# Banded attention scores in a small vision tower: the mask added behind the scores, at the images' seams

## The edit

The attention entries no longer begin with the mask matmul. The score matmul of the first image opens the accumulation in each head's partitions, and after the sixteen score matmuls one matmul adds the mask in 63 columns: nine groups of seven columns, at a distance of 37. A group is the last three keys of an image, its zero key, and the first three keys of the next image. The scores move up by four columns in the bank, so that the first and the last group have room. The tile `band` (37 columns) gives way to `edges` (7 columns), which GpSimd fills with two copies instead of one. Two matmuls of 384 columns write zeros into the two score banks at the start, behind the warm-up. The expert layer's entries keep their mask matmul.

```diff
+EDGE = TOK - 1 - WINDOW_SIDE
+FIRST = EDGE + 1
...
-        band = sb("band", [128, KEYS], BF16)
+        edges = sb("edges", [128, FIRST + EDGE], BF16)
...
-            return score[n % 2][:, 0:GI * KEYS].rearrange("p (i t) -> p i t", t=KEYS), width
+            return score[n % 2][:, FIRST:FIRST + GI * KEYS].rearrange("p (i t) -> p i t", t=KEYS), width
...
-            pool.memset(band[:], 0.0).then_inc(zeroed, 1)
+            pool.memset(edges[:], 0.0).then_inc(zeroed, 1)
...
-            nc.gpsimd.tensor_copy(band[:, 0:TOK], bfc[:, 128:128 + TOK]).then_inc(band_s, 1)
+            nc.gpsimd.tensor_copy(edges[:, 0:EDGE], bfc[:, 128 + TOK - EDGE:128 + TOK]).then_inc(band_s, 1)
+            nc.gpsimd.tensor_copy(edges[:, FIRST:FIRST + EDGE], bfc[:, 128:128 + EDGE]).then_inc(band_s, 1)
...
+            for b in score:
+                nc.tensor.matmul(b[:, 0:384], zeros[:, 0:128], zeros[:, 0:128].unsqueeze(1).broadcast_to([128, 3, 128]),
+                                 start=True, stop=True)
...
-                    idn, mask = ident_bf, band[:] if kind == "attn" else causal_bf
-
-                nc.tensor.matmul(s[:, :, 0:width], idn, mask.unsqueeze(1).broadcast_to([128, GI, width]), start=True,
-                                 stop=False, skip_group_check=True)
+                    idn, mask = ident_bf, causal_bf
+
+                if kind != "attn":
+                    nc.tensor.matmul(s[:, :, 0:width], idn, mask.unsqueeze(1).broadcast_to([128, GI, width]), start=True,
+                                     stop=False, skip_group_check=True)
...
-                                               start=False, stop=True, skip_group_check=True)
+                                               start=(kind == "attn" and im == 0), stop=True, skip_group_check=True)
+                if kind == "attn":
+                    seams = score[n % 2][:, 0:(GI + 1) * KEYS].rearrange("p (i t) -> p i t", t=KEYS)[:, :, 0:FIRST + EDGE]
+                    ins = nc.tensor.matmul(seams, ident_bf, edges[:].unsqueeze(1).broadcast_to([128, GI + 1, FIRST + EDGE]),
+                                           start=False, stop=True, skip_group_check=True)
```

More of the change, by code:

```diff
@@ L892, in scores @@
                     pe.wait_ge(ld_const, 32)
-                    pe.wait_ge(band_s, 1)
+                    pe.wait_ge(band_s, 2)
                 if n >= 2:
```

## The computation

```python
k_win = k_pad[:, idx]                      # 65 keys around each query, zeros outside the image
v_win = v_pad[:, idx]
score = jnp.einsum('blhd,blwhd->blhw', q, k_win) / jnp.sqrt(HEAD_DIM)
weights = jax.nn.softmax(score, axis=-1)
out = jnp.einsum('blhw,blwhd->blhd', weights, v_win)
```

## Baseline

| | before |
|---|---|
| time, median of 3 runs | 121.96 us (lowest 121.11, highest 561.58) |
| time of the profiled execution | 121.46 us |
| its span | 119.7 us |
| TensorE matmuls busy | 109.4 us, 91% of the span |
| VectorE busy | 76.8 us, 64% |
| ScalarE busy | 71.4 us, 60% |
| GpSimd busy | 21.5 us, 18% |
| share of the chain that ended last | TensorE 66%, VectorE 16%, ScalarE 5% |
| mean granted TensorE clock | 0.997 |

### One profiled run, no edit

How to read it: one execution, slowest core, us unless ns; L and a number is a source line. 1 busy time by engine, 2 the same in 40 slices (tenths; PEclk the granted TensorE clock), 3 DMA queues, 4 the chain that set the end, 5 groups by cost and what they waited for, 6 DMA issues and landing times.

```text
span 119.7 us, 3567 instructions
## 1 busy us (share of the span) xinstructions
PE 109.4 (91%) x1411; PEld 97.0 (81%) x1411; DVE 76.8 (64%) x232; ACT 71.4 (60%) x196; POOL 21.5 (18%) x32
## 2 busy tenths in 40 slices
PE   6979999999999999999999899999868999897940
PEld 4769998987799888889998899899767898795930
DVE  0467848730582844593876776876847678998581
ACT  4469855459938758654458666652364485447450
POOL 6003614471400910000007900000000000000000
PEclk9999999999999999999999999999999999999998
DMA  3999999100000000000000000000000000000102
GB/s 92 255 362 404 416 424 398 43 0 5 3 0 5 3 0 0 5 0 5 0 5 0 0 0 5 0 5 0 0 3 0 8 0 5 0 5 0 54 20 74
DMA packets 3675, 7.80 MB, mean 65 GB/s; under 512 B 844, under 2 KB 1996, under 8 KB 3532
## 3 DMA queue, kind: packets, MB, share of 16 engines
q1 hardware_dynamic: 3660, 7.59, 17.6%
HBM read 7.14 MB, written 0.44 MB: 63 GB/s over the span
## 4 chain that ended last, share of the span: by engine, by line
PE 66%; DVE 16%; ACT 5%; issue 5%; DMA 4%; SPq 2%; DVEq 0%; ACTq 0%
PE proj L846 10%; PE score L913 8%; PE outp L944 6%; PE outp L813 4%; PE proj L831 4%; DMA x_f<-x_t 4%; PE trans L923 4%; PE proj L835 3%; PE proj L832 3%; PE score L813 3%; PE proj L838 3%; PE proj L839 3%; PE score L902 2%; PE proj L969 2%; DVE ln_st L670 2%
## 5 line engine op out<-in xcount | busy, mean ns | idle before, releaser
L478 ACT ACTIVATE pt_t<-trans,image_t 108x216 f32<-108x216 f32 (+1 forms) x48 | 16.5, 419 | 2.3 <-PE trans L923 2.3
L469 ACT ACTIVATE score<-d_t 128x296 f32<-128x296 f32 (+1 forms) x16 | 6.7, 418 | 10.8 <-DVE d_t L635 10.7
L913 PEld LDWEIGHTS score<-k_t,q_t 64*36 64x36 f32 x480 | 10.3, 111 | 3.1 <-issue 1.4
L913 PE MATMUL score<-k_t,q_t 64*36 64x37 f32 (+1 forms) x480 | 12.1, 196 | 0.1
L644 DVE TENSOR_REDUCE sm_t<-score 128x8 f32<-128x288 f32 x16 | 7.2, 449 | 7.6 <-ACT score L469 7.5
L632 DVE TENSOR_REDUCE mx_t<-score 128x8 f32<-128x296 f32 (+1 forms) x16 | 7.3, 456 | 4.5 <-PE score L913 4.4
L969 PE MATMUL proj<-wo_hi,x_hi 128*108 128x192 f32 (+1 forms) x36 | 9.5, 264 | 0.0
L971 PE MATMUL proj<-wo_lo,x_hi 128*108 128x192 f32 (+1 forms) x36 | 9.2, 256 | 0.0
L974 PE MATMUL proj<-wo_hi,x_lo 128*108 128x192 f32 (+1 forms) x36 | 9.2, 256 | 0.0
L444 ACT ACTIVATE q_t<-proj 128x288 f32<-128x288 f32 x12 | 4.9, 410 | 6.5 <-PE proj L839 6.3
L499 ACT ACTIVATE ln_ln<-ln_mv,const 108x1 f32<-108x1 f32 (+1 forms) x12 | 3.5, 294 | 8.6 <-DVE ln_mv L673 8.6
(11 more groups left out here) (170 smaller groups left out, 331.2 us busy)
## 6 DMA issues: line engine op xcount, KB each, us to landing
ffn_f<-f_w SPq DMA_DIRECT2D x1, 1088.0 KB, 12.6
wqk_f<-w_qk SPq DMA_DIRECT2D x2, 512.0 KB, 8.1
x_f<-x_t SPq DMA_DIRECT2D x2, 432.0 KB, 5.7
wv_f<-w_v SPq DMA_DIRECT2D x1, 768.0 KB, 6.9
wo_f<-w_out SPq DMA_DIRECT2D x1, 768.0 KB, 9.7
x_f<-x_t SPq DMA_DIRECT2D x2, 288.0 KB, 4.7
tw_f<-tok_w SPq DMA_DIRECT2D x2, 256.0 KB, 4.4
wqk_f<-w_qk SPq DMA_DIRECT2D x2, 256.0 KB, 5.0
```

Source lines behind the costliest of these rows:

```text
L478: nc.scalar.activation(pt_t[:, n % 2, 0:tiles, :, i], trans[0:ROWS, 0:tiles, :, 0:TOK], ACT.Copy, scale=image_t[:, i:i + 1]).then_inc(spli ...
L913: ins = nc.tensor.matmul(s[64 * h:64 * h + TOK, im, 0:width], q, k_t[rows, n % QK_RING, im, 0:width], start=False, stop=True, skip_group_c ...
```

## A guess before measuring

TensorE was taken to bound the kernel where the change acts. Twelve savings of 0.07 us made 0.8 us, with the start's zeroing absorbed: 121.96 - 0.8 = 121.2 us, range 120.2 to 122.4.

## Measured

The edit saved 0.55% of the run time.

The changed kernel took 120.84 us (median of 20 runs, 120.38 to 121.49). The kernel before, run beside it, took 121.58 us. The ratio is 0.9945 with a 95% interval of 0.9926 to 0.9965, which is 0.67 us faster, between 0.4 and 0.9 us. The forecast was 121.2 us, 0.76 us under the 121.96 us from which it started.

A forecast was written before the change was run, and what follows sets the result against it.

The forecast's parts named there:

- TensorE sets the end where the change acts, and nearly all of the saving lies on its chain: Between 17.7 and 73.5 us the waits run matmul to matmul, leaving TensorE only for two layer-norm stretches; 0.8 us saved.
- 0.07 us saved per entry: Twelve attention entries: new mask matmul 0.11 us against a mean of about 0.18 us for the old, 0.8 us in all.
- The mask's price of 0.14 or 0.24 us: Old mask matmul ahead of the scores: 0.14 us after a projection, 0.24 us after the matmuls that weigh the values.
- the saving in the width: Attention masks: 233 columns fewer are about 0.10 us each at the full clock, if streaming is what the mask costs.
- The zeroing at the start is taken up by the wait for input: Two added zeroing matmuls cost TensorE 0.3 to 0.6 us, absorbed by its 0.76 us idle for loaded input at 8.61 us.
- the warm-up's pace: Basis for the zeroing's cost at the start: 20 warm-up matmuls of 256 columns in 4.45 us.
- The way to the other side: Score groups: full-array matmul waits for 64-row tiles to drain, next group for it; 0.3 us a group, 123.4 us total.

## Afterwards

### Why the time fell by 0.67 us

The main cause: the mask matmul has 63 columns instead of 296, and where TensorE has no other engine to wait for, each attention entry's score step (mask and score matmuls of one group of eight images and one pair of heads) holds it 0.10 to 0.20 us less. Narrowing the mask without moving it gave 120.89 us, as good as the changed kernel's 120.84 us. Cut at events that all kernels share, the time has four stages: from the q and k projections of entry 1 to the end of entry 3's scores; from there to the layer-norm statistics of the first group's second tile; on to those of the second group's first tile; and to VectorE's last copy. The second took 27.64 us before and 26.77 us after, 0.87 us less. The other three together changed by no more than 0.10 us. All four shrank from 100.14 us to 99.30, 99.32 and 99.34 us in three profiles (two of the changed kernel, one of it with a shorter zeroing). That is 0.8 us, and the timed ratios of the changed kernel, 0.9945 and 0.9913 when it was run again, stand for 0.67 and 1.06 us.

The forecast, 121.2 us and 0.8 us saved, held. It started from 121.96 us, the median of three runs, where twenty gave 121.58 us; that is why the time itself came out 0.36 us lower. Its steps held unevenly, and that the sum came so near was partly luck:

**TensorE sets the end where the change acts, and nearly all of the saving lies on its chain.** This held for entries 4 to 8 only. For entries 0 to 3 and 9 to 11 it was wrong. TensorE waits in the changed kernel for work of other engines that the mask matmul used to overlap. Its waits between 12 and 84 us, second profile of the changed kernel (instruction, releaser: us in total, times, longest):

```profile
PE score L920 <- ACT k_t L449: 0.5, 2, 0.3
PE proj L837 <- DVE h_lo L697: 0.3, 1, 0.3
PE proj L837 <- ACT v_t L466: 0.2, 1, 0.2
```

Here `k_t` is ScalarE's copy of the keys, `v_t` that of the values, and `h_lo` the low part of the normalised features. Before, the same view has one line, the wait for `h_lo`. Entry 3 shows what happens. TensorE's timeline before, and then of the changed kernel:

```profile
31.82 0.29 PE L902 MATMUL score<-band,bfc 128*128 128x296 bf16 x1
32.20 0.76 PE L913 MATMUL score<-k_t,q_t 64*36 64x37 f32 x32
32.88 0.72 PE L944 MATMUL outp<-pt_t,v_t 108*64 108x108 f32 x12
```

```profile
32.27 0.76 PE L920 MATMUL score<-k_t,q_t 64*36 64x37 f32 x32 [0.34 <-ACT k_t L449]
32.96 0.21 PE L925 MATMUL score<-edges,bfc 128*128 128x63 bf16 x1
33.10 0.72 PE L955 MATMUL outp<-pt_t,v_t 108*64 108x108 f32 x12
```

Before, the mask needs neither q nor k, so it runs while ScalarE still copies k. Now the scores come first and TensorE stands still. The chain of waits of the changed kernel goes through ScalarE here:

```profile
31.53 0.30 ACT q_t L447
31.83 0.30 ACT k_t L449
32.13 0.14 issue
32.27 0.76 PE score L920 x25
```

It stays on ScalarE from 26.9 to 32.1 us and again from 70.7 to 73.0 us, where the chain of the kernel before stays on TensorE. In both kernels entry 3's scores start 0.14 us after the copy of k ends (32.06 and 32.20 us before, 32.13 and 32.27 us after), so TensorE could not start them earlier for having less to do. The mask then costs 0.14 us behind the scores (32.96 to 33.10), where it is 0.04 us with a projection behind it; here the value matmuls, which use a part of the array, follow directly, as the first score matmul follows the narrow mask kept ahead, also after 0.14 us. What entries 0 to 2 had saved was gone by here (a wait for `v_t` had taken 0.11 us of it already): the first stage is 16.46 us before and 16.46 us after. With the narrow mask kept ahead of the scores it was 16.26 us. In the third stage, which stayed at 23.4 us, entry 9's saving went into the wait for `h_lo` that both kernels have. Entry 10 saved 0.20 us too, but the transposes behind it then waited 0.12 us for VectorE's probabilities, entry 11 waited for `k_t` and saved nothing, and the value matmuls at 77.19 us lost another 0.11 us.

**0.07 us saved per entry.** This term was too small by half. The old mask was counted as 0.18 us and the new one as 0.11 us. The starts show 0.23 us from the old mask to the first score matmul, and 0.04 us from the new one to the next step where nothing was awaited. Behind value matmuls the whole step fell from 0.92 to 0.72 us. Behind a projection or a transpose the score matmuls themselves start 0.09 us later than the mask did (in entry 6, 0.22 us after the last projection matmul instead of 0.14 us), so 0.10 us of the 0.20 us is left. Summed over the nine entries in which no wait changed or swallowed the saving that is some 1.3 us, or 1.5 us with the 0.02 us by which the matmul after next follows sooner. Of this 0.8 us reached the end. The two errors cancelled, which is luck: a saving that was mis-sized by half, and the 0.6 to 0.7 us that waits, and the dearer mask of entry 3, took back.

The mask's price of 0.14 or 0.24 us that the forecast took from the chain of waits was a poor measure. The chain gives the changed kernel's mask in entry 5 a piece of 0.14 us, while the next start comes 0.03 us later, and the projection behind it has a piece of 1.78 us where it had 1.88 us before. The chain goes from one modelled end to the next and books 0.10 us of the following step under the mask. Taking the 63-column mask out altogether gave 0.54 us over the whole kernel, not twelve times 0.14 us.

**Width or place.** The forecast saw the saving in the width. With the mask narrowed but left ahead of the scores the four stages take 99.38 us, 0.76 us less than before, and the timed ratio is 0.9939. With the mask moved but left at full width they take 99.93 us, 0.21 us less, ratio 0.9972. Each has a share in the second stage (0.46 and 0.67 us), but they don't add: together they gave 0.87 us. In the first stage the place loses what the width wins. For the kernel as a whole the width was thus nearly all of the gain; the 0.06 us between 99.38 and 99.32 us is less than what two profiles of the same work differ by (0.16 us).

The Trainium skill ("TensorE: Matmul & The Clock Gate", Back-to-back issue gap) puts an isolated matmul's spacing at the full clock at N/2.4 + 2.5 ns. By that, 233 columns are an estimated 97 ns. The difference agrees in the trace with the narrowed mask ahead of the scores: 0.14 us instead of 0.23 us to the next start. The distances themselves are 0.11 us longer than the estimates of 29 and 126 ns by the same formula.

**The zeroing at the start is taken up by the wait for input.** This held. It was put at 0.3 to 0.6 us; the warm-up's pace that was named for it gives 0.67 us for 768 columns, and it took 0.64 us in one execution and 0.33 us in others. Added alone to the kernel before it gave a ratio of 0.9992, and cut from 384 to 16 columns in the changed kernel it gave 0.9916 where the full one gave 0.9913.

**The way to the other side,** a switch from the 64-row tiles to the full array and on at 0.3 us a group, did not come. The Trainium skill ("TensorEngine Tiling (Array Packing)", Key Properties) says that changing the tiling mode drains TensorE. The starts in the trace fit a price on both sides of the scores. Between a projection's last matmul and the next start it is 0.22 us if a score matmul follows and 0.14 us if the full-array mask does. From the start of the last score matmul to the next start pass 0.12 us, against at most 0.04 us from one score matmul to the next. But this second price stood in the kernel before as well (0.12 us to a projection, a transpose or a value matmul), so the moved mask adds none of it: the score step is 0.68 us without the mask and 0.72 us with it. Whether these prices are a drain was not tested.

### What to carry to other kernels

Price a short matmul by the distance of starts between the steps on either side of it, not by its own record or by its piece in the chain of waits; the same 63 columns read as 0.21, 0.14 and 0.04 us, and one matmul further on 0.02 us of the 0.04 us had come back. Before moving work behind an operation that waits, ask what the work was filling: here a matmul that needed no fresh operand covered part of a copy, and moved behind the matmuls that wait for the copy, it left TensorE idle and then came on top. The narrow mask left in its old place gave the same time. When two profiled spans differ by less than their starts scatter, compare the same stretch, from one event to another, in several profiles; here it repeated within 0.04 us for the changed kernel and within 0.16 us for the kernel before with and without the zeroing, while the spans did not.

### What the runs showed of the hardware that was not expected

- A matmul of 296 columns on the full array behind sixteen small matmuls delayed the start of a following projection by only 0.04 us, its second matmul by 0.07 us more, and the start of following transposes by 0.14 us (entry 6). With 63 columns both starts came 0.04 us later. Value matmuls, which use a part of the array, came 0.23 us after the start of the 296 columns and 0.14 us after that of the 63 (entry 3). Why the projection may start so early was not tested.
- The same start ran at two paces. The two zeroing matmuls of 384 columns took 0.64 us (5.31 to 5.95) in one execution and 0.33 us (4.62 to 4.95) in another, which is 1.2 and 2.3 columns a nanosecond. In the first, the record of the full granted clock (the level of 2.4 GHz) begins at 6.2 us; in the second at 3.9 us, and there the warm-up matmuls of 256 columns go from 0.21 us apart to 0.11 us. TensorE had run the same warm-up matmuls since 1.06 us in both.
- With the input landing as it did, the start of entry 1's projections scattered from 16.15 to 17.10 us between kernels whose work ahead of it was nearly the same, more than the whole effect of the change.
